# Event slots from sorted lists per batch, and running sums of x in two rounded parts

## What was changed

The matrix is rounded to fp32r, ScalarE writes relu(x) rounded to fp32r, VectorE writes what the rounding left, and PE sums both; the theta terms are multiplied by 1000 instead. The floors are values of plus or minus one half: VectorE makes them for five groups by a comparison, ScalarE for three by a sign. Instead of differences, PE sums each batch's floors over time into one 64 x 256 accumulator (two copies of 32 batches), which holds the number of steps before the event plus a fine part that tells the channel. Two maxima with a replacement between them give a sorted list of 16 for each batch, prefix sums over the batches give slot offsets, and the 256 slots fetch their batch's list with small matmuls. A slot is now one event, and the slot that leads its token carries the token's route (masked matrices for ranks and places). `WARM_MID = (2, 2, 2, 1, 1, 2)` counts plain matmuls that are put between the small ones. A channel's list in a slot has one entry instead of three, so the maps take 4 matmuls for a pair of experts instead of 12.

```diff
+            numbers(channel_row[:, :], [[1, H]]).then_inc(consts, 1)
+            g.memset(below[:, :], -0.5).then_inc(masks, 1)
+            g.memset(above[:, :], 2.0 ** -60).then_inc(masks, 1)
+            pool.wait_ge(consts, 7)
+            g.tensor_scalar(fine_row[:, :], channel_row[:, :], FINE, 0.0, ALU.mult, ALU.add).then_inc(masks, 1)
+            g.memset(middle_row[:, :], float(T // 2)).then_inc(masks, 1)
+            g.memset(half_tri[:, :, :], 0.5).then_inc(consts, 1)
+            numbers(slot1[:, :], [[1, SLOTS]], 1).then_inc(slot1_set, 1)
+            numbers(list_no[:, :], [[1, LIST]], 0, H // 2).then_inc(masks, 1)
+            numbers(lists[:, 2 * LIST:2 * LIST + 1], [[0, 1]], T, T).then_inc(masks, 1)
+            g.memset(more_lists[:, LIST:LIST + 1], 1.0).then_inc(masks, 1)
+            g.memset(picked[:, :, LIST:LIST + 1], 1.0).then_inc(masks, 1)
+            pool.wait_ge(consts, 8)
+            pool.wait_ge(masks, 13)
+            for i in range(2):
+                g.affine_select(out=half_tri[B:2 * B, i, :].rearrange("p (u b) -> p u b", u=2),
+                                in_=half_tri[B:2 * B, i, :].rearrange("p (u b) -> p u b", u=2), compare_op=ALU.is_ge, fill=0.0,
+                                base=i - 1, pattern=[[0, 2], [1, B]], channel_multiplier=-1).then_inc(masks, 1)
+            for u in range(2):
+                at = slice(u * B, (u + 1) * B)
+                numbers(slot_from[at, :], [[1, SLOTS]], 1, -(H // 2)).then_inc(masks, 1)
+                numbers(slot_to[at, :], [[1, SLOTS]], 1 - H // 2, -(H // 2)).then_inc(masks, 1)
...
+            g.affine_select(out=cum_tile[:, :], in_=cum_tile[:, :], compare_op=ALU.is_ge, fill=0.0, base=0,
+                            pattern=[[1, P]], channel_multiplier=-1).then_inc(masks, 1)
+            g.affine_select(out=ident_b[:, :], in_=ident_b[:, :], compare_op=ALU.not_equal, fill=1.0, base=0,
...
                 if g >= len(CUM):
-                    pe.wait_ge(floored, g - len(CUM) + 1)
-                nc.tensor.matmul(CUM[g % 4][:, 0:GW], cum_seq[:, :],
-                                 rate[:, g % RING, :, :].rearrange("p j c -> p (j c)"),
+                    wait_floors(pe, g - len(CUM))
+                pe.wait_ge(cum_r_set, 1)
+                pe.wait_ge(rates, g + 1)
+                nc.tensor.matmul(CUM[g % 4][:, 0:GW], cum_r[:, :], x_hi[:, g % RING, :, :].rearrange("p j c -> p (j c)"),
                                  start=True, stop=False)
+                pe.wait_ge(rests, g + 1)
+                nc.tensor.matmul(CUM[g % 4][:, 0:GW], cum_r[:, :], x_lo[:, g % RING, :, :].rearrange("p j c -> p (j c)"),
+                                 start=False, stop=False)
...
-            def difference(g):
-                pe.wait_ge(floored, g + 1)
-                if g == 2:
-                    pe.wait_ge(router_out, 1)
-                if g >= 3:
-                    pe.wait_ge(counted, 2 * (g - 2))
-                nc.tensor.matmul(DIF[g % 3][:, 0:GW], step_seq[:, :],
-                                 floors[:, g % RING, :, :].rearrange("p j c -> p (j c)"),
-                                 start=True, stop=True).then_inc(diffs, 1)
...
+            def weigh(g):
+                wait_floors(pe, g)
+                part = zone_half if g in SIGN_GROUPS else zone
+                for i in range(2):
+                    at = B - 2 - BPT * (2 * g + i)
+                    mm = nc.tensor.matmul(q2_ps, part[:, at:at + 2 * B], floors[:, g % RING, i, :],
+                                          start=False, stop=(g == XG - 1 and i == 1))
+                mm.then_inc(weighed, 1)
...
             for g in range(XG):
                 cumulate(g)
+                if g == 0:
+                    pe.wait_ge(masks, MASKS)
+                    pe.wait_ge(zone_set, 2 * BPT)
+                    nc.tensor.matmul(q2_ps, ones_b[0:1, 0:2 * B], fine_row[:, :], start=True, stop=False)
+                    nc.tensor.matmul(q2_ps, ones_b[0:1, 0:2 * B], middle_row[:, :], start=False, stop=False)
                 if g:
-                    difference(g - 1)
-            count_active(0)
-            difference(XG - 1)
-            def compact_tile(j):
-                if j < TILES - POOL_TILES:
-                    pe.wait_ge(slotted, j + 1)
-                else:
-                    pe.wait_ge(slotted2, j + 1 - (TILES - POOL_TILES))
+                    weigh(g - 1)
+            weigh(XG - 1)
...
+            pe.wait_ge(events_set, 1)
+            for i in range(2):
+                mm = nc.tensor.matmul(offset_ps[:, i:i + 1], half_tri[B:2 * B, i, :], events[B:2 * B, :], start=True, stop=True)
+            mm.then_inc(offsets, 1)
+            keep_warm(WARM_MID[1])
+            pe.wait_ge(lists_set, 1)
+            for t in range(ST):
+                mm = nc.tensor.matmul(list_ps[:, t, :], batch_of[0:B, t * P:(t + 1) * P], lists[:, :], start=True, stop=True)
+            mm.then_inc(fetched, 1)
+            pe.wait_ge(levels_set, 1)
+            for t in range(ST):
+                nc.tensor.matmul(levels_ps[t], batch_of[B:2 * B, t * P:(t + 1) * P], levels[B:2 * B, :],
+                                 start=True, stop=True).then_inc(level_rows, 1)
+            pe.wait_ge(more_set, 2)
+            for t in range(ST):
+                mm = nc.tensor.matmul(more_ps[:, t, :, :], batch_of[0:B, t * P:(t + 1) * P], more_lists[:, :], start=True, stop=True)
+            mm.then_inc(fetched_more, 1)
...
                 for k in range(KC):
-                    mm = nc.tensor.matmul(slotsT_ps[k], spikes[:, j, k * P:(k + 1) * P], to_slot[:, j, :],
-                                          start=(j == 0), stop=(j == TILES - 1))
...
+                    mm = nc.tensor.matmul(turned_ps[t][:, k, :], spikes[:, t, k * P:(k + 1) * P], ident_b[:, :], start=True, stop=True)
+                mm.then_inc(turned_s, 1)
+            pe.wait_ge(info_set, 1)
...
-            for t in range(ST):
-                for k in range(KC):
-                    mm = nc.tensor.matmul(keyed_ps[t][:, k * P:(k + 1) * P], spikesT[:, k, t * P:(t + 1) * P],
-                                          key_diag[:, k, :], start=True, stop=True)
...
+            for t in range(ST):
+                mm = nc.tensor.matmul(rank_ps_s[:, t, :], lead_cum[:, t, :], chosen[:, t, :], start=True, stop=(t == 0))
+                if t:
+                    mm = nc.tensor.matmul(rank_ps_s[:, t, :], lead_ones[:, :], chosen[:, 0, :], start=False, stop=True)
+            mm.then_inc(ranked, 1)
...
+            nc.scalar.copy(cum_r[:, :], cum_seq[:, :]).then_inc(cum_r_set, 1)
+            def take_rates(g):
                 act.wait_ge(x_in[g], 16)
-                nc.scalar.activation(rate[:, g, :, :].rearrange("p j c -> p (j c)"),
-                                     x_sb[:, 2 * g:2 * g + 2, :].rearrange("p j c -> p (j c)"),
-                                     ACT.Relu, scale=float(DT)).then_inc(first_rates, 1)
...
+                if g >= RING:
+                    act.wait_ge(cums, g - RING + 1)
+                nc.scalar.activation(x_hi[:, g % RING, :, :].rearrange("p j c -> p (j c)"),
+                                     x_sb[:, 2 * g:2 * g + 2, :].rearrange("p j c -> p (j c)"), ACT.Relu).then_inc(rates, 1)
+            def sign_floors(g):
+                act.wait_ge(cums, g + 1)
+                if g >= RING:
+                    act.wait_ge(weighed, g - RING + 1)
+                nc.scalar.activation(floors[:, g % RING, :, :].rearrange("p j c -> p (j c)"), CUM[g % 4][:, 0:GW],
+                                     ACT.Sign, bias=above[:, 0:1]).then_inc(signed, 1)
+            take_rates(0)
+            take_rates(1)
+            act.wait_ge(masks, MASKS)
+            for g in range(2, XG):
+                take_rates(g)
+                if g - 1 in SIGN_GROUPS:
+                    sign_floors(g - 1)
             nc.scalar.activation(warm[:, 1:2], warm[:, 0:1], ACT.Exp).then_inc(warmed, 1)
+            act.wait_ge(weighed, XG)
+            nc.scalar.activation(signs[B:2 * B, :], q_act_ps, ACT.Sign, bias=below[B:2 * B, 0:1],
+                                 accum_out=events[B:2 * B, 0:1]).then_inc(events_set, 1)
+            nc.scalar.activation(levels[B:2 * B, :], q_act_ps, ACT.Copy, bias=1.0).then_inc(levels_set, 1)
+            act.wait_ge(turned_s, 1)
+            nc.scalar.copy(spikesT[:, :, 0:P], turned_ps[0]).then_inc(spikesT_out, 1)
+            act.wait_ge(lead_set, 1)
+            for t in range(ST):
+                nc.scalar.activation(lead_cum[:, t, :], cum_tile[:, :], ACT.Copy, scale=lead[:, t:t + 1]).then_inc(lead_mats, 1)
+            nc.scalar.activation(lead_ones[:, :], ones_b[:, :], ACT.Copy, scale=lead[:, 0:1]).then_inc(lead_mats, 1)
+            act.wait_ge(inactive_set, 2)
             for t in range(ST):
                 nc.scalar.activation(limit[:, t, :], first_two[:, :], ACT.Identity, scale=inactive[:, t:t + 1],
```

(149 more changed lines are left out.)

289 lines of the change are left out of this document (98 added, 191 removed).

## What the kernel has to compute

```python
# x: (32, 64, 256), cond: (32, 256), router_w: (8, 256), w1: (8, 256, 1024), w2: (8, 1024, 256)
rates = relu(x) * 0.001
c = cond[:, None, :] + cumsum(rates, axis=1)
fl = floor(c)
prev = concatenate([floor(cond)[:, None, :], fl[:, :-1, :]], axis=1)
s = (fl - prev) / 0.001                      # most rows (tokens) are all zero
s = s.reshape(2048, 256)
probs = softmax(s @ router_w.T)              # 8 experts, the best 2 of each token
top_v, top_i = top_k(probs, 2); top_v /= sum(top_v)
# capacity C = 640 tokens an expert, in token order; a token keeps an expert while its rank < C
h = gelu(einsum(expert_in, w1)); y = einsum(h, w2)
out = x + sum over the two kept experts of gate * y[token]
```

## Baseline

| what | before |
|---|---|
| time, median of 3 runs | 67.27 us (67.25 to 67.76) |
| the profiled execution's own time | 67.27 us |
| its span in the trace | 65.6 us |
| mean granted TensorE clock | 0.949 |
| PE busy in 6.0 to 17.4 us | 11.40 of 11.40 us |
| VectorE / ScalarE busy in 6.0 to 17.4 us | 7.80 / 6.25 us |
| PE / VectorE busy in 17.4 to 23.7 us | 5.34 / 5.31 of 6.30 us |
| PE / VectorE busy in 23.7 to 28.9 us | 2.07 / 4.32 of 5.20 us |
| PE busy in 34.2 to 59.2 us | 24.98 of 25.00 us |

### Profiler output for the unedited kernel

How to read it: one execution, slowest core, us unless ns; L and a number is a source line. 1 busy time by engine, 2 the same in 40 slices (tenths; PEclk the granted TensorE clock), 3 DMA queues, 4 the chain that set the end, 5 groups by cost and what they waited for, 6 DMA issues and landing times.

```text
span 65.6 us, 1291 instructions
## 1 busy us (share of the span) xinstructions
PE 52.5 (80%) x435; PEld 32.6 (50%) x435; DVE 36.3 (55%) x165; ACT 25.8 (39%) x60; POOL 18.2 (28%) x55
## 2 busy tenths in 40 slices
PE   3974999999679972199959999999999999993000
PEld 1312434554345661044629668986597656661000
DVE  0386098877799677988689904777060022025000
ACT  0599425756770039309995300681026002000000
POOL 6799933000002500306678800000000000000830
PEclk9999999999999999965899999999999999999955
DMA  0499999999999999600577950499899992000120
GB/s 0 128 360 289 363 356 353 347 337 345 348 348 349 347 351 349 212 16 0 95 197 248 320 221 35 96 312 327 254 360 383 383 381 79 0 0 0 45 96 10
DMA packets 13545, 14.82 MB, mean 226 GB/s; under 512 B 652, under 2 KB 13046, under 8 KB 13536
## 3 DMA queue, kind: packets, MB, share of 16 engines
q1 hardware_dynamic: 12608, 12.62, 59.4%
q0 software_dynamic: 816, 2.01, 9.8%
q10 hardware_dynamic: 112, 0.07, 0.4%
HBM read 13.08 MB, written 2.36 MB: 236 GB/s over the span
## 4 chain that ended last, share of the span: by engine, by line
PE 64%; POOL 9%; DVE 7%; DMA 7%; issue 6%; ACT 1%; POOLq 0%; DVEq 0%
PE bank L662 22%; PE bank L646 12%; PE bank L501 11%; DMA w_got<-in_L_ffn_w_dram,w_index 7%; PE bank L552 6%; POOL out_dram L476 3%; PE bank L507 3%; PE bank L518 2%; POOL cum_seq L394 2%; PE bank L678 2%; PE bank L567 1%; PE bank L488 1%; ACT limit L790 1%; PE bank L679 1%; PE bank L672 1%
## 5 line engine op out<-in xcount | busy, mean ns | idle before, releaser
L662 PE MATMUL bank<-w_sb,spare_sb 128*64 128x256 f32 x128 | 14.7, 382 | 0.0
L662 PEld LDWEIGHTS bank<-w_sb,spare_sb 128*64 128x64 f32 x128 | 8.8, 137 | 4.5
L488 PE MATMUL bank<-ones_b 128*128 128x512 bf16 x23 | 8.8, 526 | 1.1 <-POOL ones_b L380 1.1
L646 PE MATMUL bank<-ev_pair,w_got 128*128 128x128 f32 x64 | 7.8, 278 | 0.8 <-DMA w_got<-in_L_ffn_w_dram,w_index 0.8
L476 POOL DMA_INDIRECT out_dram<-floors,out_index x2 | 2.0, 1017 | 23.1 <-DVE floors L1092 22.8
L501 PE MATMUL bank<-rate,cum_seq 128*128 128x512 f32 x16 | 8.4, 604 | 0.0
L770 ACT ACTIVATE spikes<-bank 128x256 bf16<-128x256 f32 x16 | 6.0, 379 | 5.3 <-PE bank L518 5.2
L646 PEld LDWEIGHTS bank<-ev_pair,w_got 128*128 128x128 f32 x64 | 7.4, 192 | 1.3 <-DMA w_got<-in_L_ffn_w_dram,w_index 1.3
L902 DVE TENSOR_SCALAR floors<-bank 128x512 bf16<-128x512 f32 x8 | 5.5, 690 | 3.5 <-PE bank L507 3.2
L783 ACT ACTIVATE spare_sb<-bank 128x512 f32<-128x512 f32 x8 | 4.8, 597 | 6.6 <-PE bank L646 6.6
L996 DVE TENSOR_SCALAR rate<-bank,pair_gate 128x256 f32<-128x256 f32 x4 | 1.9, 484 | 9.2 <-PE bank L662 9.2
(11 more groups left out here) (176 smaller groups left out, 79.3 us busy)
## 6 DMA issues: line engine op xcount, KB each, us to landing
w_sb<-in_L_ffn_w_dram SPq DMA_DIRECT2D x8, 1024.0 KB, 11.1
x_sb<-in_x_dram SPq DMA_DIRECT2D x8, 256.0 KB, 4.5
out_dram<-x_sb SPq DMA_DIRECT2D x1, 2048.0 KB, 14.3
cond<-in_cond_dram ACTq DMA_DIRECT2D x2, 32.0 KB, 2.2
w_got<-in_L_ffn_w_dram,w_index POOLq DMA_INDIRECT x4, 6.3
cond<-in_cond_dram SPq DMA_DIRECT2D x1, 32.0 KB, 1.9
x_rows<-in_x_dram,out_index POOLq DMA_INDIRECT x2, 4.0
out_dram<-floors,out_index POOLq DMA_INDIRECT x2, 2.9
```

The costliest lines, as they stand in the source:

```text
L488: nc.tensor.matmul(bank[2][:, 0:4 * P], ones_b[:, :], ones_b[:, :].unsqueeze(1).to_broadcast([P, 4, P]), start=True, stop=True)
L646: mm = nc.tensor.matmul(HID[d % 2][half][:, i * PAIRS:(i + 1) * PAIRS], w1_got[:, d, f * P:(f + 1) * P], ev_pair[:, d, :], start=True, sto ...
L662: mm = nc.tensor.matmul(Y[d % 2][at, :], hT[:, d % 2, f, at], w2_sb[:, 2 * d + side, f, :], start=(f == 0), stop=(f == FC - 1))
```

## Expected

One chain through stream, lists, gather and a PE-bound expert stage was taken to bound the kernel. The stream ending 0.8 us later and lists saving 1.6 us took 0.8 us off, giving 66.4 us, range 64.8 to 68.1.

## Timing with the edit

Slower: a run takes 5.9% more time than it did.

| kernel | time, us | ratio to before |
|---|---|---|
| before, 12 runs | 68.58 median (67.25 to 69.26) | 1 |
| after, 12 runs | 72.34 median (71.06 to 73.65) | 1.0589, 95% interval 1.0524 to 1.0653 |

The change made the kernel slower, by 5.9% or 4.0 us. Some executions of both kernels are slower than the rest, so the ratio compares the undisturbed ones (67.25 to 67.76 us before, 71.06 to 71.79 after), while the traced execution of the changed kernel took 73.65 us; where it shows more than the 4.0 us of the ratio, the surplus belongs to that execution.

A forecast was written before the change was run, and what follows sets the result against it.

The forecast's parts named there:

- the list end near 9.8 us: GpSimd's list of constants: more iotas, row arithmetic and small triangles move its end from near 7.7 to about 9.8 us.
- two fp32r passes ... at 0.22 us each, so 0.4 us a group leave PE: Stream: two fp32r passes, estimated at 0.22 us each, replace the fp32 one, taking 0.4 us a group off PE.
- about 1.1 us each: Stream: seven groups after the first, bound by VectorE and its hand-overs with ScalarE, not PE, about 1.1 us each.
- VectorE's rest (0.69 us, as estimated): Stream: VectorE gains a two-operand fp32 pass over 512 elements a group, about 0.7 us by estimate.
- 9.8 us instead of 11.4: Lists, from the stream to the first gather index: new steps total 9.8 us instead of 11.4, saving 1.6 us.
- 18.2 was forecast: Stream: the last group was expected to end near 18.2 us, 0.8 us later than before.
- the forecast gain of 0.8 us: Whole kernel: stream 0.8 us later, lists 1.6 us shorter, together 0.8 us off; gather and expert stage shift along.
- The strongest way to a slower end: Constants come later still and PE, without the compaction's steady work, loses its clock between the lists: 68.4 us.

## Looking back

### Why the prediction was wrong

The prediction was 66.4 us, faster by 0.8 us, with a range up to 68.1; the kernel became 5.9% slower, 72.34 us in the median.

**The main cause: TensorE at half clock through the stream of running sums.** Before, three plain matmuls (they compute nothing) kept TensorE busy right up to the first sum at 6.78 us. After, the stream starts at 7.33 us, because ScalarE rounds the matrix and then the first x ahead of it, and TensorE is idle in front of it (0.94 us in one trace, 1.36 us in another) and again behind the first group until GpSimd has made all constants (0.47 and 0.98 us). Then the matmuls take double time from 9.7 to 20.4 us in the one trace and to 22.4 us in the other, where the granted clock is recorded as 0.50, 1.2 GHz, though TensorE is busy without a gap. A group takes 2.17 us, not 1.24. With eight plain matmuls added in the idle times and nothing else changed, the clock is 2.4 GHz all through, the stream ends at 20.5 us, not 24.6 or 25.2, and the kernel takes 69.43 us; the ratio to before falls from 1.0589 to 1.0324. By the ratios that is 1.8 us (2.65% of 67.3) of the 4.0 lost, the largest single part, and it is 4.7 us between the traced executions of the two kernels (74.09 and 69.42). The kernel before, with its three plain matmuls ahead of the stream taken out and an idle time of 1.74 us in their place, took 70.46 us.

The runs show that this stretch without matmuls goes with the low clock, but not a simple rule. In two variants the three plain matmuls ran at the high level (0.82 us) and the stream was low after 1.68 us of idle time. In the first trace of the changed kernel those three were slow already (1.46 us), so the high level had not come yet and was not lost. The kernel before had 1.23 us of idle time up to 5.77 us and was fast from 5.96 us on. All eight traces begin low: the first eight plain matmuls take 3.27 to 3.60 us, 0.41 to 0.45 us each, against 0.22 at the high level. The Trainium skill, "TensorE: Matmul & The Clock Gate", section "What's actually happening", has the low level as the default, which activity releases. The traces agree with it on the default; the release came after very different stretches of work, the longest here 12.7 us.

**The second part: the wait for the constants.** With this wait cut down to what the stream uses, on top of the added matmuls, the kernel took 68.58 us, ratio 1.0216: 0.7 us by the ratios. Their intervals overlap, but the stream ends 1.03 us earlier and the slowest of these four runs (68.83) is below the fastest of the others (69.37). This step of the prediction held: it had the list end near 9.8 us, and the last constant was there at 9.63 us.

**The rest, about 1.45 us (2.16% of 67.3).** With clock and wait mended the stream still ends at 19.48 us against 18.37. Three steps of the prediction failed here. 
- "two fp32r passes ... at 0.22 us each, so 0.4 us a group leave PE": at the high clock the first pass takes 0.43 us on the chain and the second 0.23, and the weighing of the floors, which the sum left out, 0.34 where the difference took 0.22. A group is 1.24 us of PE against 1.30: 0.06 leaves, not 0.4. 
- "about 1.1 us each" for the seven groups: at the high clock six take 1.34 us each and the last 2.42, since it goes to VectorE for its floors and back. In every second group TensorE waits for VectorE's rest (0.69 us, as estimated), which waits for ScalarE's rounded x, which stands behind ScalarE's floors of 0.69 us. At the low clock a group takes 2.17 us. 
- "9.8 us instead of 11.4" for the lists: they take 10.35 us from the end of the stream to the first gather index (10.22 with clock and wait mended), 0.55 us more than estimated. The 11.4 was counted from the seventh difference, at 17.41 us, where the chain leaves the old stream, while the last difference ended at 18.37. By that count 1.1 us is saved, not 1.6; from the true end it was 10.46 us before, and the gain is 0.1 to 0.25 us.

From the index to the gather's start 0.37 us more pass than before (1.25, not 0.88), with the same GpSimd instruction. The profile's chain there comes from ScalarE, which now clears the last two of four gather targets until 35.62 us, 0.56 us ahead of the gather; before, it was done with them at 26.86 us, ahead of the index. By the code the first gather waits only for the first clearing, done long before, so this is a candidate and not shown; no run moved the clearings.

**What gave the wrong sign.** The prediction priced the idle time on TensorE by its length alone, with the matmul times of before, and that is its largest error. It is not the whole of it: with the clock restored the kernel is still 3.2% slower than before (ratio 1.0324, 1.0227 to 1.0421), with the wait cut as well still 2.2%. With the clock restored and the full wait still there, as the prediction had it, the stream ends at 20.51 us where 18.2 was forecast, 2.3 us more, and the lists take 10.24 us and not 9.8. These terms of the sum turn the forecast gain of 0.8 us into a loss of about 1.9 by themselves.

**The strongest way to a slower end** was named as late constants and a clock lost between the lists, at 68.4 us. The clock was low, but in the stream, where the matmuls are the chain and each pays in full. Between the lists the clock is 0.50 too, from 28 us on in the trace after; VectorE leads the chain there, and the stretch from the stream's end to the index took the same time as before (10.35 and 10.46 us).

### What to carry to other kernels

A new wait ahead of a matmul stream can cost more than its length: look at the idle time of TensorE on both sides of it, and price the stream at 1.2 GHz as well (here 2.17 us a group, not 1.24) before trusting the sum. Where work is moved to the front of such a stream (a cast of the matrix, more constants), cut each wait down to what the next instruction reads and fill what is left with matmuls that nobody needs; here the two together gave back 3.7 points of the 5.9%. And when a stage's length is read from a chain of waits, take its end from the last instruction of its kind in the timeline, for the chain may leave it by an earlier one.

### What the runs showed of the hardware

- The low clock held on under full load for very different times: 9.7 to 22.4 us with fp32r passes and no gap, 7.4 to 17.7 us with the waits split, 7.3 to 13.5 us with fp32 passes. Both fp32 streams that started low came up sooner than the fp32r ones (the kernel before with the idle time was fast again from about 13 us, after a start at 7.6). What decides it stays open.
- Two of the traces give the granted clock as 1.00 where matmuls of one shape take twice their time: the changed kernel's first one from 9.7 to 20.4 us (0.43 us at L536, 0.23 later), and the old kernel with the idle time from 7.6 to 12.5 us. The Trainium skill, "TensorE: Matmul & The Clock Gate", section "Seeing it yourself", calls such clock events of the profile unreliable, and both traces agree. The duration of one matmul shape over time is the surer reading.
- Of two fp32r passes of one shape, back to back at the high clock, the first held the chain for 0.43 us and the second, where it didn't wait for its input, for 0.23, in every group. Why the first costs more was not tried.
- Work without a result made the kernel faster: eight added plain matmuls brought the changed kernel's median from 74.05 to 69.43 us and its fastest run from 71.48 to 69.37.
